# Perceiver attention: the maximum for the first two units of a step is written by ScalarE instead of multiplied in by TensorE

## The diff under test

Once per half TensorE spreads minus the maximum over all partitions ("spread"), and ScalarE copies that into an SBUF tile `seed`. At the end of each step but the last, ScalarE writes that tile into the banks of the first two units of the next step ("seed"), and those units start with the three other products, which add onto it. Step 0 is not seeded, and a unit is left as it was when its banks were not filled whole since the maximum or the narrow last block of keys or values went through them (`seeded_scores`). Left out of the diff: the engine's old copy of `wait_read`, start flags of the value and output products, and buffers for row statistics that are allocated elsewhere.

```diff
@@ -1691,9 +1691,9 @@
 PLACES = ((0, 0), (0, 1), (0, 0), (0, 2))
 
 
-def turns_of(place):
-
-    lanes = [[(head, m) for m in range(4)] for head in range(2)]
+def turns_of(place, first):
+
+    lanes = [[(head, m) for m in range(first, 4)] for head in range(2)]
     for head in range(2):
         lanes[head].insert(place[head], ("fill", head))
     return [turn for both in zip(*lanes) for turn in both]
@@ -1740,7 +1740,7 @@
                 made[0:2] = [g + 1, 0]
             produce = [("produce", *made)] if made != [None] * 4 else []
             if s == 0:
-                order += produce
+                order += produce + [("spread", h)]
                 if h:
                     order.append(("denominators", h - 1))
                     order += [("add", h - 1, i) for i in tiles_of(LAST)]
@@ -1765,6 +1765,8 @@
                 order.append(("scale", h - 1))
             if s == CHUNKS + 2 and h:
                 order.append(("output", h - 1))
+            if s < LAST:
+                order += [("seed", h, i) for i in tiles_of(s + 1)[0:2]]
         assert not ahead
     h = HALVES - 1
     order.append(("denominators", h))
@@ -1774,18 +1776,34 @@
     return order
 
 
+def seeded_scores(order, entries):
+
+    asked = {e[1:3] for e in order if e[0] == "seed"}
+    whole = [False, False]
+    out = {}
+    for n, e in enumerate(entries):
+        if e[0] == "scores":
+            if e[1:3] in asked and whole[n % 2]:
+                out[e[1:3]] = len(out) + 1
+            elif e[2] < TILES:
+                whole[n % 2] = True
+        elif e[0] == "shift" or e[0] == "produce" and LAST in (e[2], e[4]):
+            whole[n % 2] = False
+    return out
+
+
 def perceiver_attention(k, A, rows):
 
     nc = k.nc
     S = {name: k.sig("pair_" + name, True) for name in (
         "cleared", "weights_even", "weights_odd", "wo_even", "wo_odd", "made", "expd", "high", "low", "valued", "qhigh", "qlow", "shifted", "filled", "peaked",
-        "largest", "raw_keys", "first_low", "z_high", "z_low", "wk_high", "wk_low", "negated", "added", "summed", "pooled", "denominated", "inverted", "evacuated", "scaled", "joined")}
+        "largest", "raw_keys", "first_low", "z_high", "z_low", "wk_high", "wk_low", "negated", "spread", "seeded", "added", "summed", "pooled", "denominated", "inverted", "evacuated", "scaled", "joined")}
     order = perceiver_order()
-    ringed = ("queries", "produce", "scores", "shift", "denominators", "output")
+    ringed = ("queries", "produce", "scores", "shift", "spread", "denominators", "output")
     entries = [e for e in order if e[0] in ringed]
     place = {e: n for n, e in enumerate(entries)}
     number = {}
-    for kind in ("queries", "scores", "shift", "denominators", "output", "add", "peak", "evacuate", "invert", "scale", "sum",
+    for kind in ("queries", "scores", "shift", "spread", "denominators", "output", "add", "peak", "evacuate", "invert", "scale", "sum",
                  "pool", "split", "split_weights"):
         number.update({e: n + 1 for n, e in enumerate([e for e in order if e[0] == kind])})
     highs = {e: n + 1 for n, e in enumerate([e for e in order if e[0] == "produce" and e[1] is not None])}
@@ -1795,6 +1813,8 @@
     produced_keys = {e[1:3]: e for e in highs}
     split_entries = [e for e in order if e[0] == "split"]
     scored = {e[1:3]: number[e] for e in entries if e[0] == "scores"}
+    scores_entry = {e[1:3]: e for e in entries if e[0] == "scores"}
+    seeded = seeded_scores(order, entries)
     fills = []
     for e in order:
         if e[0] == "fill":
@@ -1811,6 +1831,7 @@
         q_high = [k.sb("pair_q_high", [P, HALF], F32R, ctx=ctx) for _ in range(2)]
         q_low = [k.sb("pair_q_low", [P, HALF], F32R, ctx=ctx) for _ in range(2)]
         q_shift = k.sb("pair_q_shift", [P, HALF], F32R, ctx=ctx)
+        seed = k.sb("pair_seed", [P, 2, HALF], ctx=ctx)
         z_high = k.sb("pair_z_high", [P, 2, BLOCK], F32R, ctx=ctx)
         z_low = k.sb("pair_z_low", [P, 2, BLOCK], F32R, ctx=ctx)
         wk_high = k.sb("pair_wk_high", [P, 2, P], F32R, ctx=ctx)
@@ -1876,6 +1897,31 @@
         def two_steps_back(h, s):
             return (h, s - 2) if s >= 2 else (h - 1, s - 2 + BLOCKS)
 
+        def wait_read(engine, e):
+            n = place[e] - 2
+            if n < 0:
+                return
+            old = entries[n]
+            if old[0] == "queries":
+                wait(engine, "qlow", number[old])
+            elif old[0] == "produce":
+                if old in first_keys:
+                    wait(engine, "raw_keys", first_keys[old])
+                elif old in highs:
+                    wait(engine, "low", highs[old] - len(first_keys))
+                if old in made_values:
+                    wait(engine, "valued", made_values[old])
+            elif old[0] == "scores":
+                wait(engine, "expd", number[old])
+            elif old[0] == "shift":
+                wait(engine, "shifted", number[old])
+            elif old[0] == "spread":
+                wait(engine, "spread", number[old])
+            elif old[0] == "denominators":
+                wait(engine, "denominated", number[old])
+            elif old[0] == "output":
+                wait(engine, "joined", number[old])
+
         with nc.Block() as block:
             @block.sync
             def _(sp):
@@ -1890,27 +1936,7 @@
                 LOADS = 4 * 16
 
                 def wait_free(e):
...
+                    wait_read(pe, e)
 
                 def queries(e, h):
                     wait_free(e)
...
@@ -1956,7 +1982,11 @@
                               stop=True).then_inc(S["filled"].sem, 1)
 
                 def scores(e, h, i, f):
-                    wait_free(e)
+                    with_seed = (h, i) in seeded
+                    if with_seed:
+                        wait(pe, "seeded", seeded[h, i])
+                    else:
+                        wait_free(e)
                     if i == 0:
                         wait(pe, "cleared", 4)
                         wait(pe, "qlow", number["queries", h])
@@ -1970,11 +2000,13 @@
                         left = (one_rows[heads[head], 0:n], k_high[heads[head], r, columns],
                                 k_low[heads[head], r, columns], k_high[heads[head], r, columns])[m]
                         right = (q_shift, q_high[h % 2], q_high[h % 2], q_low[h % 2])[m][heads[head], :]
-                        return pe.matmul(slot(e)[0:n, head, :], left, right, start=m == 0, stop=m == 3)
-
-                    turns = [(head, m) for m in range(4) for head in range(2)]
+                        return pe.matmul(slot(e)[0:n, head, :], left, right, start=m == 0, stop=m == 3,
+                                         skip_group_check=with_seed)
+
+                    first = 1 if with_seed else 0
+                    turns = [(head, m) for m in range(first, 4) for head in range(2)]
                     if f is not None:
-                        turns = turns_of(PLACES[i % 4])
+                        turns = turns_of(PLACES[i % 4], first)
                     final = [turn for turn in turns if turn[0] != "fill"][-1]
                     for turn in turns:
                         if turn[0] == "fill":
@@ -2004,6 +2036,13 @@
                         last = pe.transpose(slot(e)[:, 0, t * P:(t + 1) * P], peak[:, t:t + P], k.ident[:])
                     last.then_inc(S["made"].sem, 1)
 
+                def spread(e, h):
+                    wait_free(e)
+                    for head in range(2):
+                        last = pe.matmul(slot(e)[:, head, :], one_rows[heads[head], :], q_shift[heads[head], :], start=True,
+                                         stop=True)
+                    last.then_inc(S["made"].sem, 1)
+
                 def denominators(e, h):
                     wait_free(e)
                     wait(pe, "pooled", number["pool", h, LAST, "third"])
...
@@ -2035,6 +2074,8 @@
                         add(e, *e[1:])
                     elif e[0] == "shift":
                         shift(e, *e[1:])
+                    elif e[0] == "spread":
+                        spread(e, *e[1:])
                     elif e[0] == "denominators":
                         denominators(e, *e[1:])
                     elif e[0] == "output":
@@ -2101,6 +2142,15 @@
                     elif e[0] == "shift":
                         wait_made(act, e)
                         act.activation(q_shift[:], slot(e)[:, 0, :], ACT.Copy).then_inc(S["shifted"].sem, 1)
+                    elif e[0] == "spread":
+                        wait_made(act, e)
+                        act.activation(seed[:], slot(e), ACT.Copy).then_inc(S["spread"].sem, 1)
+                    elif e[0] == "seed":
+                        if e[1:] in seeded:
+                            entry = scores_entry[e[1:]]
+                            wait_read(act, entry)
+                            wait(act, "spread", e[1] + 1)
```

(11 more changed lines are left out.)

## What the kernel has to compute

```python
def _L1_xcond_ref(x, latents, shift, scale, ...):        # x: 6404 context rows, latents: 1024 rows, D = 128
    x = layer_norm(x, ln1_w, ln1_b)
    lat = layer_norm(latents, ln2_w, ln2_b) * (1.0 + scale[:, None, :]) + shift[:, None, :]
    q = jnp.einsum('bld,ed->ble', lat, Wq)
    kv_in = jnp.concatenate((x, lat), axis=-2)            # 7428 rows
    k, v = jnp.split(jnp.einsum('bld,ed->ble', kv_in, Wkv), 2, axis=-1)
    q, k, v = (to_heads(q), to_heads(k), to_heads(v))     # 16 heads of 64
    logits = jnp.einsum('bhqd,bhkd->bhqk', q * attn_scale, k * attn_scale)
    w = jax.nn.softmax(logits.astype(jnp.float32), axis=-1)
    out = jnp.einsum('bhqk,bhkd->bhqd', w, v)
    return jnp.einsum('ble,de->bld', out, Wo)             # heads joined first
...
x = x + _L0_xcond_ref(cond_1024, ctx_1024, _layernorm(x), ...)   # slot attention
x = x + _L0_ffn_ref(_layernorm(x), ...)                          # causal attention and 16 experts
x = x + _L1_xcond_ref(ctx_1024, _layernorm(x), cond_1024, cond_1024, ...)
x = x + _L1_ffn_ref(_layernorm(x), ...)                          # 4 dense experts
```

## Where the time went without the edit

| | |
|---|---|
| time, median of 3 runs | 3472.3 us (3472.14 to 3477.58) |
| profiled execution, span | 3467.6 us |
| TensorE (PE) busy | 3161.2 us, 91% |
| VectorE (DVE) busy | 2477.6 us, 71% |
| GpSimd (POOL) busy | 2020.0 us, 58% |
| ScalarE (ACT) busy | 1753.5 us, 51% |
| attention stage, units from first to last | 1069.5 to 3367.9 us |
| granted TensorE clock, 1500 to 3300 us | 1.00 |

### One profiled run, no edit

How to read it: one execution, slowest core, us unless ns; L and a number is a source line. 1 busy time by engine, 2 the same in 40 slices (tenths; PEclk the granted TensorE clock), 3 DMA queues, 4 the chain that set the end, 5 groups by cost and what they waited for, 6 DMA issues and landing times. The chain is left out here.

```text
span 3467.6 us, 51309 instructions
## 1 busy us (share of the span) xinstructions
PE 3161.2 (91%) x18553; PEld 1869.9 (54%) x18553; DVE 2477.6 (71%) x4344; ACT 1753.5 (51%) x2179; POOL 2020.0 (58%) x1288
## 2 busy tenths in 40 slices
PE   5979798487459999999999999999999999999998
PEld 3757677233425555555555555555655555555445
DVE  6979898753268777877777777787777778768533
ACT  5758576244224455455455445545545554554442
POOL 3857566111234666666666666666666667666770
PEclk8989899567679999999999999999999999999998
DMA  1000000000400000000000000000000000000001
GB/s 63 1 1 1 1 1 1 12 1 1 145 20 3 1 1 1 4 1 1 4 1 1 1 4 1 1 4 1 1 4 1 1 1 2 1 1 1 1 1 36
DMA packets 20602, 28.49 MB, mean 8 GB/s; under 512 B 5124, under 2 KB 12424, under 8 KB 20232
## 3 DMA queue, kind: packets, MB, share of 16 engines
q1 hardware_dynamic: 19016, 22.09, 1.9%
q0 software_dynamic: 1344, 3.15, 0.3%
HBM read 21.56 MB, written 3.67 MB: 7 GB/s over the span
## 5 line engine op out<-in xcount | busy, mean ns | idle before, releaser
L2065 ACT ACTIVATE pair_probs<-banks 128x1024 f32<-128x1024 f32 (+1 forms) x944 | 966.3, 1027 | 979.5 <-PE banks L1973 927.5
L2128 DVE TENSOR_REDUCE pair_peaks<-banks 128x1 f32<-128x512 f32 (+1 forms) x1800 | 1085.4, 665 | 262.3 <-PE banks L1954 248.3
L2226 POOL TENSOR_TENSOR pair_total_pool<-pair_total_pool,pair_probs 128x1536 f32<-128x1536 f32 x208 | 725.3, 3487 | 627.6 <-DVE pair_total L2142 622.4
L1996 PE MATMUL banks<-pair_probs,pair_values 128*64 128x512 f32 (+1 forms) x3776 | 872.4, 600 | 0.0
L1954 PE MATMUL banks<-pair_k_high,pair_q_high 64*128 64x512 f32 (+1 forms) x1920 | 568.1, 442 | 19.7 <-DVE pair_peaks L2121 10.1
L2215 POOL TENSOR_TENSOR pair_total_pool<-pair_total_pool,pair_probs 128x1024 f32<-128x1024 f32 x224 | 536.8, 2396 | 38.8 <-POOL pair_total_pool L2226 21.3
L2142 DVE TENSOR_TENSOR pair_total<-pair_total,pair_probs 128x512 f32<-128x512 f32 (+2 forms) x464 | 461.2, 994 | 97.5 <-ACT pair_probs L2065 70.1
L1996 PEld LDWEIGHTS banks<-pair_probs,pair_values 128*64 128x64 f32 (+1 forms) x3776 | 248.4, 136 | 469.2 <-issue 381.6
L1973 PE MATMUL banks<-pair_q_shift,pair_one_rows 64*128 64x512 f32 (+1 forms) x1888 | 475.5, 396 | 3.1 <-ACT pair_probs L2065 3.1
L1954 PEld LDWEIGHTS banks<-pair_k_high,pair_q_high 64*128 64x128 f32 x1920 | 262.2, 184 | 350.2 <-issue 202.5
L1973 PE MATMUL banks<-pair_q_high,pair_k_high 64*128 64x512 f32 (+1 forms) x1888 | 426.5, 390 | 0.0
(11 more groups left out here) (335 smaller groups left out, 4051.6 us busy)
## 6 DMA issues: line engine op xcount, KB each, us to landing
expert_w<-in_fc SPq DMA_DIRECT2D x32, 256.0 KB, 3.6
context_rows<-in_ctx SPq DMA_DIRECT2D x10, 320.0 KB, 6.1
dense_w<-in_We SPq DMA_DIRECT2D x2, 1024.0 KB, 9.1
experts_in<-expert_zeros SPq DMA_DIRECT2D x1, 1024.0 KB, 3.8
expert_b<-in_fc_b SPq DMA_DIRECT2D x2, 512.0 KB, 5.0
expert_rows<-experts_in SPq DMA_DIRECT2D x16, 64.0 KB, 1.9
experts_out<-expert_result POOLq DMA_DIRECT2D x4, 256.0 KB, 4.4
row_parameters<-in_rows SPq DMA_DIRECT2D x1, 896.0 KB, 8.0
```

Source lines behind the costliest of these rows:

```text
L1996: last = pe.matmul(out[heads[head], :], values[0:n, ring_of(h // 2, i // 4), i % 4, heads[head]], probs_of(h, i)[0:n, head, :], start=i == ...
L2065: act.activation(probs_of(h, i)[0:n], slot(e)[0:n], ACT.Exp, scale=1.0 / 8.0).then_inc(S["expd"].sem, 1)
L2128: v.reduce_max(peaks[:, head, t, b:b + 1], fill_bank(f, head)[:, 0:width(b)], axis=AX).then_inc(S["peaked"].sem, 1)
L2226: pool.tensor_tensor(pooled[:], pooled[:], three, ALU.add).then_inc(S["pooled"].sem, 1)
```

## Measured

Slower: a run takes 0.85% more time than it did.

The changed kernel takes 3502.7 us (median of 4 runs, 3500.6 to 3506.4) against 3472.2 us before: ratio 1.0085, 95% interval 1.0071 to 1.0099. The profiled execution has a span of 3498.8 us against 3467.6 us, 31.2 us more.

What follows compares the result with a forecast made beforehand. TensorE, busy 397 of 400 us in the attention stage, was taken as the bound. From 3472 us, 46 of step gains came off and 33 were added (27 waits after step 0, perhaps 6 spread and denominators): 3459 us, range 3432 to 3488.

Steps and rivals of the forecast that it cites:

- TensorE sets the pace, and 434 pairs of products are taken from it: Attention stage: TensorE busy 397 of 400 us; 434 ones-row pairs at 0.23 us each removed, 100 us of TensorE work.
- The first unit's shortening brings the third unit forward by 0.23 us, the second unit's does nothing: Within a step: third unit waits for the first's exponential, so it comes 0.23 us earlier; shortening unit two only lengthens the wait.
- A step gains 0.22 us, 46 us in all: Steps of the attention stage: each gains about 0.22 us, and 208 such steps 46 us.
- the strongest way to slower: Third unit of a step: fills' maxima hold it, the gain vanishes, 33 us stay: 3505 us; chance of slower 0.20.
- After step 0 the seeds wait for the output copy, 27 us in all: After step 0: ScalarE's output copy is ahead of the seeds; waits of 1.6 to 2.0 us, 15 times, 27 us.
- Spread and denominators cost 6 us: Spread products, and denominators that wait for another slot, cost perhaps 6 us more.
- Steps 6 and 7 gain like ordinary steps: Steps 6 and 7: no term of their own; a step was given a gain of about 0.22 us.

## Review

### Why the prediction was wrong

The prediction said 3459 us, with a range of 3432 to 3488; the kernel takes 3502.7 us, 0.85% slower than before (ratio 1.0085, 1.0071 to 1.0099). The main cause: at two places of every half (one place in the first half), ScalarE's queue holds the seeds, its writes of minus the maximum into the score banks, behind work that can start only when TensorE has finished, and TensorE then waits for the seeds: together 37 us. With the seeds left out at those two places alone, 377 of 434 staying, the kernel took 3461.4 us, 0.34% less than the kernel before. The second cause: the gain that was to pay for this came out at less than half its size. Step by step (a half has 15 steps of up to four units of scores):

- **TensorE sets the pace, and 434 pairs of products are taken from it: right.** Of 1888 ones-row products 1020 are left. In an ordinary step of the changed kernel ScalarE and VectorE still wait for TensorE (1.60 and 1.74 us). That a pair is worth 0.23 us is right too, but by luck: the prediction took it from sixteen adds in 3.65 us, and those start two at a time, 0.43 us apart.
- **The first unit's shortening brings the third unit forward by 0.23 us, the second unit's does nothing: right.** The third unit started 2.32 us after the first and not 2.55. With a seed for the first unit only, ordinary steps of even halves took 8.57 us (8.56 with both, 8.65 before).
- **A step gains 0.22 us, 46 us in all: wrong in its size, the largest miss.** An even step gained 0.09 us, an odd one 0.08; in the kernel without the seeds after steps 0 and 6 all gains come to about 22 us (15.7 in the ten ordinary steps, 4.9 in step 1, 1.5 in steps 6 and 7). The third unit opens with two fills (scores of the next half), and the second one's bank is free only when VectorE has taken a maximum. Before, that maximum was ready about 2.43 us after the step's first product and the exponential about 2.50; once the exponential came 0.23 us earlier, the maximum was last. With maxima over half of the columns the step fell to 8.42 us, while the kernel before with the same maxima stayed at 8.65. The last half, which has no fills, gained 0.25 us a step (7.96 to 7.71). The prediction named this as the strongest way to slower, at 3505 us, and gave slower a chance of only 0.20; the times of the maxima stood in the trace of the kernel before. That its 3505 us is close to the measured time is luck: it let the whole gain vanish and kept 33 us of cost, and in fact 22 us of gain stayed and the cost was 50.
- **After step 0 the seeds wait for the output copy, 27 us in all: right.** TensorE stood still for 1.62 us there in each of the 15 halves that have such a copy. Steps 0 and 1 cost 35.6 us more than before; 3.5 stay without those seeds and 4.9 belong to the clock (below), which leaves 27.2. Of these, 24.1 fall in the 15 halves, 1.6 each, at the lower end of the predicted 1.6 to 2.0; the other 3.1 fall in the first half, which has no output copy and which the prediction left out: TensorE waited 2.69 us there for the copy into the seed tile and the first seed. One of the seeds started at 2109.25 us, right behind the output copy that started at 2108.76, though its tile had been ready, and its banks read, since 2105.23. The Trainium skill's page "PSUM — Partial Sum Buffer", section "Engine vs sequencer instructions", says that ScalarE's queue is strictly first in, first out; the trace agrees.
- **Spread and denominators cost 6 us: about right.** Step 0 without its seeds was 8.3 us longer over the 16 halves.
- **Steps 6 and 7 gain like ordinary steps: wrong, a term was missing.** After step 6 the output product takes one of the two score slots, VectorE has to read it, and the second unit's seed waits for that: 3.31 us of idle ScalarE in one case, with the first exponential queued behind it. Steps 6 and 7 cost 7.9 us more than before and are 1.5 us below it without those seeds, so this is 9.4 us. With a seed for the first unit only, step 6 fell back to 9.66 us (even) and 11.48 (odd), from 10.19 and 12.54. The prediction had read step 0 for what stands ahead of the seeds in the queue, and not step 6, although the list `ringed` in the code names the output product.
- **No term for the clock: a small omission.** In four of the 15 halves after the first the wait after step 0 was followed by a lower granted clock (0.50 from 2864 to 2866 us in one of them); measured against its other halves that cost 4.9 us together. In the kernel before no half from 1 to 15 lost clock there.

Sum for the attention stage: -22 of gains, +8.3 of spread, +27.2, +9.4, +4.9 make +28 us, where the prediction had -46 and +33; the stage, from its first exponential to its last, became 27.9 us longer.

### What to carry to other kernels

Moving work from a full engine to a half-idle one is paid by when that engine can do it: go through its queue in order for every phase of the loop, and where a new item stands behind one that waits for the full engine, the full engine waits in turn; two such places here cost 37 us, more than the 22 us that the other 377 seeds gave. When a wait is shortened, look for what ends at almost the same moment, since the next wait in line caps the gain: here 0.09 of 0.23 us a step was left. And if the rare phases are the trouble, leave the old form there and change only the ordinary step: that kernel took 3461.4 us, against 3474.5 for the kernel before.

### What was not expected of the hardware

A stop of TensorE of the same length was sometimes followed by a lower clock and sometimes not. Two stretches of the changed kernel around the wait of TensorE for the seeds after step 0, in half 12 and in half 8 (start:end, length, then busy us and instructions of PE, PEld, DVE, ACT and POOL, granted clock, DMA share, GB/s):

```profile
2850.00:2860.00 10.00, 9.87 (x66) 5.29 (x62) 6.26 (x10) 6.24 (x8) 6.44 (x4) 1.00 0.00 0
2860.00:2864.00 4.00, 2.38 (x12) 1.02 (x10) 0.10 (x1) 1.52 (x2) 2.71 (x2) 0.87 0.00 0
2864.00:2866.00 2.00, 2.00 (x12) 1.51 (x10) 1.58 (x3) 0.81 (x1) 0.00 (x0) 0.50 0.03 8
2866.00:2868.00 2.00, 2.00 (x16) 1.31 (x14) 1.72 (x4) 1.24 (x2) 0.00 (x0) 0.92 0.00 0
2868.00:2870.00 2.00, 2.00 (x16) 1.19 (x16) 1.90 (x4) 1.53 (x2) 0.00 (x0) 1.00 0.00 0
```

```profile
2266.00:2269.00 3.00, 2.49 (x12) 0.48 (x8) 0.00 (x0) 0.88 (x2) 2.83 (x2) 1.00 0.00 0
2269.00:2270.00 1.00, 0.00 (x0) 0.00 (x0) 0.00 (x0) 1.00 (x2) 0.91 (x1) 1.00 0.00 0
2270.00:2272.00 2.00, 1.89 (x16) 1.66 (x18) 1.36 (x3) 0.71 (x2) 0.00 (x0) 1.00 0.00 0
2272.00:2274.00 2.00, 2.00 (x17) 1.59 (x16) 2.00 (x4) 1.40 (x2) 0.00 (x0) 1.00 0.00 0
```

Both halves show 1.62 us of idle TensorE before the first fill. In half 12 the clock was then 0.50, the lower of its two levels (1.2 GHz), from 2864 to 2866 us, and steps 0 and 1 took 21.85 us; in half 8 it stayed at 1.00 and they took 20.50. In the kernel before, and in the one without the seeds after steps 0 and 6, no half from 1 to 15 lost clock in steps 0 and 1. With a seed for the first unit only, and with maxima over half of the columns, the stop was as long (1.61 to 1.62 us in every half from 1 to 15), and ten of 15 did, not the same ten. What decides it in a half was not tried and stays open.
